# A Mamba-2 block and a gated feed-forward on one core: the sum of squares as three additions, and the first chunk's state copied by ScalarE

### What is the reference?

```python
proj = layernorm(x) @ in_proj_w.T                  # gate, xBC, dt
xBC  = silu(causal_conv4(xBC) + conv_b)            # x (8192), B, C (8 groups x 128)
# chunks of 128 tokens, state carried from chunk to chunk, in each of 8 groups:
states = einsum('bclhn,bchl,bclhp->bchpn', B, decay_states, x * dt)
new    = carry * chunk_decay + states              # carry is zero for the first chunk
Y      = Ydiag + C @ carry * exp(cs) + x * D
yg     = Y * silu(gate)
rstd   = rsqrt(mean(square(yg), over the 1024 channels of a group) + EPS)
out    = (yg * rstd * norm_w) @ out_proj_w.T
```

### Which lines change?

VectorE's one strided `tensor_reduce` over the eight blocks becomes three `tensor_tensor` additions in place: 512 columns, then 256, then 128, each waiting for the one before. The copy of the first chunk's state moves from VectorE's `state` to ScalarE's new `first_state`, in quarter 0, ahead of `decays`; its readers wait on a semaphore of its own.

```diff
+            def first_state(u):                      # ScalarE
+                for h in range(2):
+                    act.wait_ge(s_smm, n_smm[u, 0, h])
+                    if u and h == 0:
+                        act.wait_ge(s_ymm, n_ymm[u - 1, NC - 1, 1])
+                    act.copy(st[:, h * HALF:(h + 1) * HALF], m_bank(("st", u, 0, h))[:]).then_inc(s_st0, 1)
...
                     if n == 4 and follows is not None:
+                        if c == 0:
+                            first_state(v)
                         decays(*follows)
...
             def state(u, c):                          # VectorE, now for c > 0 alone
...
-                    if c:
-                        dve.tensor_tensor(st[:, half], src[:], st[:, half], ALU.add).then_inc(s_st, 1)
-                    else:
-                        if u:
-                            dve.wait_ge(s_ymm, n_ymm[u - 1, NC - 1, 1])
-                        dve.tensor_copy(st[:, half], src[:]).then_inc(s_st, 1)
+                    dve.tensor_tensor(st[:, half], m_bank(("st", u, c, h))[:], st[:, half], ALU.add).then_inc(s_st, 1)
...
             def reduced(w, c):
+                n = n_red[w, c]
                 dve.wait_ge(s_sq, n_sq[w, c, 1])
+                dve.tensor_tensor(sg[:, 0, :], sg[:, 0, :], sg[:, 1, :], ALU.add).then_inc(s_half4, 1)
+                dve.wait_ge(s_half4, n)
+                dve.tensor_tensor(sg[:, 0, 0:256], sg[:, 0, 0:256], sg[:, 0, 256:512], ALU.add).then_inc(s_half2, 1)
+                dve.wait_ge(s_half2, n)
                 if c >= 2 or w:
                     dve.wait_ge(s_ssq, n_ssq[(w, 0) if c >= 2 else (w - 1, 1)])
-                dve.tensor_reduce(ssum[:, c % 2, :], sg[:].rearrange("p h (k n) -> p n (h k)", k=4), AX.X, ALU.add).then_inc(s_red, 1)
+                dve.tensor_tensor(ssum[:, c % 2, :], sg[:, 0, 0:128], sg[:, 0, 128:256], ALU.add).then_inc(s_red, 1)
```

More of the change, by code:

```diff
@@ L176, in build @@
         n_xtr = n_ymm = n_oh = n_xdt = n_pm = n_exp = n_y = n_yhi = n_ylo = n_sq = halves
-        n_smm = n_st = early
+        n_smm = early
+        n_st0 = table((u, h) for u in range(NU) for h in range(2))
+        n_st = table((u, c, h) for u, c in scan if 0 < c < NC - 1 for h in range(2))
         n_ye = late
@@ L188, in build @@
         s_tap, s_xdt, s_pm, s_cb, s_ye = sem("s_tap"), sem("s_xdt"), sem("s_pm"), sem("s_cb"), sem("s_ye")
-        s_y, s_yg, s_st, s_std = sem("s_y"), sem("s_yg"), sem("s_st"), sem("s_std")
+        s_y, s_yg, s_st0, s_st, s_std = sem("s_y"), sem("s_yg"), sem("s_st0"), sem("s_st"), sem("s_std")
         s_red, s_rs, s_acc = sem("s_red"), sem("s_rs"), sem("s_acc")
@@ L207, in build @@
         f_silu, f_g, f_hi, f_lo, f_down = sem("f_silu"), sem("f_g"), sem("f_hi"), sem("f_lo"), sem("f_down")
-        s_aux = sem("s_aux")
+        s_aux, s_half4, s_half2 = sem("s_aux"), sem("s_half4"), sem("s_half2")
         f_s2h, f_s2l, f_end = sem("f_s2h"), sem("f_s2l"), sem("f_end")
@@ L720, in step @@
                 if len(ring) <= 4 and follows is not None:
+                    if v is not None and c == 0:
+                        first_state(v)
                     decays(*follows)
@@ L892, in state @@
             def state(u, c):
-                if c:
-                    dve.wait_ge(s_ymm, n_ymm[u, c, 1])
+                dve.wait_ge(s_ymm, n_ymm[u, c, 1])
+                if c == 1:
+                    dve.wait_ge(s_st0, n_st0[u, 1])
+                else:
                     dve.wait_ge(s_st, n_st[u, c - 1, 1])
-                    dve.tensor_tensor(by_head(st[:]), by_head(st[:]), heads(gs[:, u % 2, R_CD + c, :]), ALU.mult).then_inc(s_std, 1)
-                    dve.wait_ge(s_std, n_std[u, c])
+                dve.tensor_tensor(by_head(st[:]), by_head(st[:]), heads(gs[:, u % 2, R_CD + c, :]), ALU.mult).then_inc(s_std, 1)
+                dve.wait_ge(s_std, n_std[u, c])
                 for h in range(2):
@@ L900, in state @@
                     dve.wait_ge(s_smm, n_smm[u, c, h])
-                    src = m_bank(("st", u, c, h))
-                    if c:
-                        dve.tensor_tensor(st[:, half], src[:], st[:, half], ALU.add).then_inc(s_st, 1)
-                    else:
-                        if u:
-                            dve.wait_ge(s_ymm, n_ymm[u - 1, NC - 1, 1])
-                        dve.tensor_copy(st[:, half], src[:]).then_inc(s_st, 1)
+                    dve.tensor_tensor(st[:, half], m_bank(("st", u, c, h))[:], st[:, half], ALU.add).then_inc(s_st, 1)
             def gated(w, k):
@@ L970, in step @@
                             y_half(v, c, 1)
-                            state(v, c)
+                            if c:
+                                state(v, c)
                         extra(n)
@@ L1200, in m_free @@
                 elif kind == "st":
-                    pe.wait_ge(s_st, n_st[tuple(key)])
+                    if key[1]:
+                        pe.wait_ge(s_st, n_st[tuple(key)])
+                    else:
+                        pe.wait_ge(s_st0, n_st0[key[0], key[2]])
                 else:
@@ L1254, in y_half @@
                 if c:
-                    pe.wait_ge(s_st, n_st[u, c - 1, 1])
+                    if c == 1:
+                        pe.wait_ge(s_st0, n_st0[u, 1])
+                    else:
+                        pe.wait_ge(s_st, n_st[u, c - 1, 1])
                     for n in range(4):
```

### Where does the old version spend its time?

The page is one execution under the profiler, slowest core; times in us unless marked ns, Lnnn a source line. Parts: engine busy times, 40 slices in busy tenths (PEclk is TensorE's granted clock), DMA queues, the critical chain, the costliest instruction groups (busy, mean ns, idle before and its releaser), DMA issues.

```text
span 2000.9 us, 27982 instructions
## 1 busy us (share of the span) xinstructions
PE 1836.9 (92%) x9936; PEld 1474.6 (74%) x9936; DVE 1433.6 (72%) x2124; ACT 1310.1 (65%) x2532; POOL 837.6 (42%) x632
## 2 busy tenths in 40 slices
PE   5578999999999999999999999999999988899797
PEld 4456777777777777777777777777778776677685
DVE  4378887888787878887888787878797877532312
ACT  4487777686767676877778687767677774333232
POOL 2022435343534444444435453444354433445353
PEclk9799999999999999999999999999999999899898
DMA  3243524252426242524252425242533342133332
GB/s 109 82 142 120 150 95 119 96 160 89 126 85 172 85 130 85 167 89 130 85 148 94 127 90 151 76 132 83 157 100 121 93 158 85 38 95 103 108 112 73
DMA packets 134250, 222.95 MB, mean 111 GB/s; under 512 B 11617, under 2 KB 65633, under 8 KB 125665
## 3 DMA queue, kind: packets, MB, share of 16 engines
q1 hardware_dynamic: 134112, 221.17, 36.1%
HBM read 215.88 MB, written 5.24 MB: 111 GB/s over the span
## 4 chain that ended last, share of the span: by engine, by line
PE 53%; ACT 17%; DVE 16%; issue 8%; DMA 3%; POOL 2%; SPq 0%; ACTq 0%; DVEq 0%; POOLq 0%
PE bank L1207 14%; PE bank L1209 13%; PE bank L1208 13%; ACT pm L645 4%; DVE ssum L920 3%; PE bank L1264 3%; DVE pm L872 3%; DVE x_ch L827 3%; DMA raw<-w_stream 3%; PE bank L1274 3%; ACT sw_h L573 2%; PE bank L1244 2%; PE bank L1258 1%; ACT L653 1%; ACT sg L673 1%
## 5 line engine op out<-in xcount | busy, mean ns | idle before, releaser
L441 POOL TENSOR_TENSOR sw_l<-raw,sw_h 128x512 fp32r<-128x512 f32 x334 | 463.5, 1394 | 830.7 <-ACT sw_h L573 830.3
L1207 PE MATMUL bank<-xT_h,sw_h 128*128 128x512 f32 x1336 | 549.2, 411 | 4.0 <-POOL sw_l L441 2.5
L1209 PE MATMUL bank<-xT_l,sw_h 128*128 128x512 f32 x1336 | 526.1, 394 | 0.0
L1208 PE MATMUL bank<-xT_h,sw_l 128*128 128x512 f32 x1336 | 525.7, 394 | 0.0
L827 DVE SCALAR_TENSOR_TENSOR x_ch<-bank,cpar,x_ch 128x511 f32<-128x511 f32 (+2 forms) x384 | 286.8, 747 | 68.4 <-ACT x_ch L621 59.3
L645 ACT ACTIVATE pm<-pm,gs 128x128 f32<-128x128 f32 x1024 | 321.4, 395 | 0.0
L1207 PEld LDWEIGHTS bank<-xT_h,sw_h 128*128 128x128 f32 x1336 | 255.0, 191 | 68.5 <-issue 16.7
L1208 PEld LDWEIGHTS bank<-xT_h,sw_l 128*128 128x128 f32 x1336 | 254.8, 191 | 56.6 <-issue 7.2
L1209 PEld LDWEIGHTS bank<-xT_l,sw_h 128*128 128x128 f32 x1336 | 253.9, 190 | 55.5
L479 POOL TENSOR_TENSOR yT_l<-x_ch,yT_h 128x512 fp32r<-128x512 f32 x128 | 188.6, 1493 | 152.3 <-ACT yT_h L666 152.3
L621 ACT ACTIVATE x_ch<-bank,cpar 128x512 f32<-128x512 f32 x128 | 99.6, 778 | 232.7 <-PE bank L1209 231.8
(11 more groups left out here) (116 smaller groups left out, 2572.4 us busy)
## 6 DMA issues: line engine op xcount, KB each, us to landing
raw<-w_stream SPq DMA_DIRECT2D x352, 256.0 KB, 3.8
pm<-css SPq DMA_DIRECT2D x64, 1024.0 KB, 4.8
ebc<-ecs SPq DMA_DIRECT2D x96, 256.0 KB, 4.6
raw<-f_stream SPq DMA_DIRECT2D x92, 256.0 KB, 2.8
acc<-x_in SPq DMA_DIRECT2D x8, 256.0 KB, 5.1
gsd<-acc SPq DMA_DIRECT2D x2, 1024.0 KB, 4.4
gs<-gsd SPq DMA_DIRECT2D x16, 128.0 KB, 3.4
x_ch<-x_in SPq DMA_DIRECT2D x8, 256.0 KB, 4.5
```

The lines of the kernel that those rows point to most:

```text
L441: pool.tensor_tensor(sw_l[:, d, :], src, sw_h[:, d, :].bitcast(fp32), ALU.subtract).then_inc(s_lo, 1)
L1207: pe.matmul(to, lh, rh, start=first, stop=False)
L1208: pe.matmul(to, ll, rh, start=False, stop=False)
L1209: return pe.matmul(to, lh, rl, start=False, stop=last)
```

### What were the times without the change?

| what | value |
|---|---|
| time, median of 3 runs | 1993.54 us (1991.92 to 2000.77) |
| profiled execution: its own time, its span | 2002.64 us, 2000.9 us |
| mean granted TensorE clock | 0.976 of full speed |
| busy: TensorE, VectorE, ScalarE, GpSimd | 92%, 72%, 65%, 42% of the span |
| reduction of the squares, L920, 128x128 from 128x1024 | 64 times, 125.8 us, 1966 ns each |
| addition over 512 columns, L889, both operands in SBUF | 96 times, 691/693/1899 ns (min/median/max) |
| copy of the first state, L907 (VectorE) | 32 times, 20.5 us, 685 ns each |
| copy of a PSUM bank by ScalarE, L659 | 16 times, 9.3 us, 583 ns each |

### What did the forecast say?

TensorE was taken to bound the kernel, waiting in each step's third quarter at the end of VectorE's chain. 1993.5 + 42 (additions waiting for GpSimd) + 9 (copy) = 2045 us, range 1984 to 2076.

### What happened to the run time?

Change in run time: +3.4%.

| | before | after |
|---|---|---|
| time, median | 1997.15 us (4 runs, 1991.92 to 2000.86) | 2062.97 us (4 runs, 2061.60 to 2064.71) |
| ratio | | 1.0335, 95% interval 1.0308 to 1.0363 |
| span of the profiled execution | 2000.9 us | 2062.9 us |
| mean granted TensorE clock | 0.976 | 0.964 |
| sum of squares: VectorE busy in its 64 sums | 125.8 us | 47.5 + 65.6 + 46.2 = 159.3 us |

The kernel is 66 us slower. The lines of the code have moved: the y product L1258 is now L1280, the sum over partitions L1281 is L1303, the pm product L1264 is L1286, and the three additions stand on L929, L931 and L935.

What follows compares the result with a forecast made beforehand.

Steps and rivals of the forecast that it cites:

- What bounds: Third quarter of a step: TensorE, the bound, waits 0.55 us and 0.80 us at the end of VectorE's chain.
- The size of the additions by themselves: Sum of squares, undisturbed: 0.69 + 0.43 + 0.29 us against 2.00 us for the reduction, at most 15 us saved over 15 steps.
- The main cause: Third quarter: two-SBUF-operand additions wait for GpSimd's operations, first sum 2.5 us later, second perhaps 1.7 us more.
- The step that missed: Third quarters: up to 63 us lost over 15 steps, but not every one meets GpSimd so; two thirds taken, 42 us.
- The copy: On ScalarE ahead of the exponentials: TensorE waits 1.1 us more for pm in 8 steps, 9 us; no wait on VectorE.
- The other way: Third quarter: additions slip between GpSimd's operations, saving 18 us, copy gives 5 back: 1981 us; faster 0.18.

### Why was the prediction right, and where it missed?

**What bounds.** The prediction, 2045 us (1984 to 2076) against the measured 2063, took the third quarter of each step as a place where TensorE waits for VectorE's chain, so that each change of the squares' sum lands on the end. It does. In one such quarter of the changed kernel's trace, the first sum ends 2.13 us later relative to its start (4.13 against 2.00 us) and TensorE's wait at the y products behind it grows by 2.13 us (0.55 to 2.68); the second sum takes 1.42 us more and the wait for it grows by 1.43 us (0.80 to 2.23). In three of the 14 steady steps the first wait had been 1.14 or 1.15 us already and grew by 1.5.

**The size of the additions by themselves.** Forecast 0.69, 0.43 and 0.29 us; the medians are 0.682, 0.428 and 0.293 us, against 1.96 us for the reduction. That half of the change is a true saving of about 0.5 us, and with the GpSimd operations of the third quarter cut to a sixteenth the kernel with the additions took 1991.8 us, where the kernel with the reduction and the same cuts took 1997.1. The whole saving is thus about 5 us where the prediction had allowed at most 15.

**The main cause.** The forecast loss was that an addition with two SBUF operands stands still while a GpSimd operation runs, and that GpSimd then gets in between two additions. That is the main cause of the measured outcome: the additions alone, with the copy left on VectorE, took 2053.1 us against 1999.0, 54 of the 66 us, and shortening nothing but GpSimd's operations beside them took 61 us off again, while it took nothing measurable off the kernel with the reduction. In the changed kernel the 256-column addition averaged 1025 ns for a median of 428 ns, the 128-column one 722 for 293. The Trainium skill, "SBUF — State Buffer", sections "Who interferes with whom" and "Summary: rules for kernel authors", says that a VectorE instruction with two SBUF inputs contends with a GpSimd instruction that reads SBUF, the second to issue standing still until the first has finished, and that `tensor_reduce` never does so on trn2. This case's traces agree: in the changed kernel `xdec` ended at 990.60 and the waiting addition at 990.88, and the reduction kept its mean, 1.97 us beside long GpSimd operations and 1.96 us beside short ones.

**The step that missed.** The prediction allowed for up to 63 us over 15 steps and took two thirds of it, 42 us, since "not every one will meet so". They all met: the durations repeat to 0.01 us in the third quarters of 14 steps, from 244 to 1638 us. The trace of the kernel before could have told so. In each of those 14 third quarters `xdec` overlapped the first reduction (it began 0.22 to 0.24 us behind the reduction's start in 11 of them and 1.02 to 1.03 us ahead of it in three), and two `yT_l` operations began 0.14 to 0.15 and 1.38 to 1.39 us behind the start of the second. That fits engines that are tied by semaphores in a fixed order. Per step the loss was a little smaller than the full figure (2.13 + 1.42 = 3.55 us where 2.5 + 1.7 = 4.2 had been worked out), and 14 times 3.55 is 50 us, near the 54 that the additions alone cost. So two errors worked against each other, too few meetings and too much for each, and that the 42 us came within 12 of the 54 is in part luck. The discount was the larger error: 54 instead of 42 us is 12 of the 18 us between 2045 and 2063; the copy's 12 instead of 9 us is 3 more, and the kernel before itself, 1997.15 beside the after runs where the sum had started from 1993.5, makes the rest.

**The copy.** Forecast 9 us, as 1.1 us more of TensorE's wait for pm in 8 steps. With nothing changed but the copy moved to ScalarE the kernel took 2011.2 us against 1999.0, a ratio of 1.0057 (1.0036 to 1.0078), so about 12 us. The traces agree with the place: the two copies took 0.96 us on the chain ahead of the exponentials, TensorE's waits for pm went from 21.5 to 27.2 us in all, and in one second quarter the wait went from 2.67 to 3.21 us, half of the 1.1 us that had been worked out. They do not account for the size. The traced execution of that kernel, 2005.4 us, was the quickest of its ten and only 2.8 us longer than the traced one of the kernel before, 2002.6 us, so the 5.7 us of waits cannot be set against the 12 us between the medians, and what makes those up stays open. One candidate shows in the windows of that kernel below. Nor had the copy been without weight on VectorE, as the prediction said: TensorE waited for it twice there, 5.2 us in all.

**The other way.** The prediction's way to a faster kernel, additions that slip between GpSimd's operations, is what the run with the cut operations made true by force, and it was worth 5 us. The prediction had counted 18 us for it, more than the 15 us that it gave elsewhere as the most that the additions could save, and its 1981 us lay outside its own range of 1984 to 2076. In the kernel as it stands the additions ran undisturbed only in the fourth quarter of the steady steps, where TensorE does not wait for the sum.

### What carries over to other kernels?

Before a one-operand VectorE instruction is replaced by several with two SBUF operands, lay GpSimd's timeline over the place: each of the new instructions can lose most of a GpSimd operation (here 1.6 us behind `xdec` and 0.95 us behind `sw_l`), so splitting an instruction multiplies the waits as well as dividing the work. Whether such a meeting recurs can be read in the trace before the change: here it stood in all 14 steady steps, and a discount was not due. And work moved to an engine with idle time is not free when it is put ahead of the one instruction there that the others wait for: here two copies of 0.96 us together, moved to ScalarE, came with a kernel 12 us slower.

### What did the runs show of the hardware?

GpSimd pays for the turns too: `xdec`, 1.91 us where it meets no addition, lasted 2.35 us, and the pair of `yT_l` 3.09 instead of 2.51 us.

In seven of the 14 steady third quarters of the changed kernel TensorE's granted clock fell to the lower of its two levels, 1.2 GHz, soon after the wait at the y products. One of them, behind a wait of 2.65 us (timeline):

```profile
1101.80 1.76 PE L1280 MATMUL bank<-c_ch,st 128*128 128x128 f32 x8 [2.65 <-DVE ebc L900]
1103.49 1.98 PE L1286 MATMUL bank<-pm,xdt 128*64 128x128 f32 x16
...
1108.13 0.58 PE L1303 MATMUL bank<-cf,ssum 128*128 128x2 f32 x4 [0.66 <-DVE ssum L935]
```

Its windows, of TensorE alone (window, length, busy time and instructions, granted clock as a share of 2.4 GHz, DMA share, GB/s):

```profile
1102.00:1104.00 2.00, 2.00 (x14) 0.54 0.00 0
...
1106.00:1108.00 2.00, 1.46 (x4) 1.00 0.77 319
```

In the other seven it stayed at 1.00, though the waits had the same length, 2.65 to 2.69 us in all 14.

It cost nothing there: sixteen pm products took 1.98 us instead of 1.09, but the wait for the second sum shrank from 2.23 to 0.66 us, and from the y products to the sum over partitions it was 6.33 us, against 6.32 us (993.85 to 1000.17) in a third quarter at full clock; in all 14 it was 6.32 to 6.34 us. The lower mean clock of the changed kernel, 0.964 against 0.976, is thus in part a mark of the waits and not a second cause. It can cost where it lasts longer: with the three additions alone, two third quarters at a mean clock of 0.54 and 0.55 took 6.88 and 6.82 us over the same stretch. And where no wait follows it may cost: with the copy alone, after the wait of 3.21 us for pm that ended at 1031.84, the projections ran on at the lower level for some microseconds (windows of that kernel, read as above):

```profile
1026.00:1031.00 5.00, 2.63 (x16) 1.00 1.03 197
1031.00:1036.00 5.00, 4.16 (x21) 0.50 0.29 104
1036.00:1041.00 5.00, 5.00 (x19) 0.81 0.51 161
```

and in the kernel before, after its wait of 2.67 us that ended at 1033.82, for less long:

```profile
1028.00:1033.00 5.00, 3.15 (x18) 1.00 1.10 222
1033.00:1038.00 5.00, 4.18 (x23) 0.66 0.47 132
1038.00:1043.00 5.00, 5.00 (x28) 1.00 0.55 156
```

How much of the copy's cost this is was not measured by itself.
